# Eight homes for probabilities, own rows normalised in a chain of their own, identity products on TensorE during the load, and a new order

**Trace summary.** One profiled execution on the slowest core, in us unless ns is written; L12 is line 12 of the kernel. 1 busy time (PEld: TensorE's weight loads), 2 busy tenths in 40 slices (PEclk: granted clock), 3 DMA queues, 4 the chain that ended last, 5 costly groups with the idle time before them and its releaser, 6 DMA issues.

```text
span 156.5 us, 2277 instructions; the slowest of 8 cores (153.1 to 156.5 us)
## 1 busy us (share of the span) xinstructions
PE 138.5 (88%) x718; PEld 90.5 (58%) x718; DVE 118.4 (76%) x283; ACT 75.8 (48%) x107; POOL 59.7 (38%) x59
## 2 busy tenths in 40 slices
PE   0019999988699999999999999999999999999982
PEld 0004677754668564856656834748678664795442
DVE  1285679988956999997758787988799468977941
ACT  3014797898245781240536760455365137553330
POOL 3001600008940299207581049999099920000000
PEclk9999999999857999999999999999999999999999
DMA  5799403007200112000000200011000000000000
GB/s 110 181 300 321 147 2 71 0 19 184 67 0 0 29 42 67 0 0 2 0 4 0 67 2 4 0 25 42 0 0 4 0 0 0 0 23 0 0 0 17
DMA packets 3757, 6.78 MB, mean 43 GB/s; under 512 B 665, under 2 KB 1314, under 8 KB 3746
## 3 DMA queue, kind: packets, MB, share of 16 engines
q1 hardware_dynamic: 3746, 6.64, 16.4%
HBM read 3.85 MB, written 0.13 MB: 25 GB/s over the span
## 4 chain that ended last, share of the span: by engine, by line
PE 65%; DVE 19%; ACT 7%; DMA 4%; issue 3%; SPq 0%; DVEq 0%
PE od L871 16%; PE st L858 10%; PE st L859 9%; DVE part L649 7%; PE free L810 6%; DMA x_sb<-in_x 4%; DVE junk L656 3%; PE od L895 3%; PE free L796 3%; PE free L880 2%; PE free L835 2%; PE od L810 2%; ACT xnT L442 2%; DVE k_hl L636 2%; PE free L788 2%
## 5 line engine op out<-in xcount | busy, mean ns | idle before, releaser
L424 POOL TENSOR_TENSOR acc<-acc,pT 128x1024 f32<-128x1024 f32 (+7 forms) x29 | 46.4, 1598 | 34.7 <-PE od L871 16.7
L508 ACT ACTIVATE pT<-st 128x1024 f32<-128x1024 f32 (+1 forms) x32 | 30.7, 973 | 41.6 <-PE st L859 38.2
L858 PE MATMUL st<-q_hh,k_hl 128*128 128x512 f32 (+4 forms) x96 | 33.3, 351 | 1.7 <-DVE q_lm L620 1.3
L859 PE MATMUL st<-q_lm,k_h 65*128 65x512 f32 (+4 forms) x96 | 31.2, 350 | 0.0
L871 PE MATMUL od<-pT,v_sb 128*64 128x512 f32 (+7 forms) x176 | 29.7, 466 | 0.0
L649 DVE TENSOR_REDUCE part<-free 128x1 f32<-128x512 f32 x30 | 20.2, 687 | 5.8 <-PE free L810 5.5
L810 PE MATMUL free<-k_hl,q_hh 128*128 128x512 f32 (+1 forms) x52 | 23.0, 463 | 0.9 <-ACT xnT L442 0.5
L858 PEld LDWEIGHTS st<-q_hh,k_hl 128*128 128x128 f32 x96 | 18.8, 196 | 8.4 <-issue 3.9
L859 PEld LDWEIGHTS st<-q_lm,k_h 65*128 65x128 f32 x96 | 18.8, 196 | 2.2
L871 PEld LDWEIGHTS od<-pT,v_sb 128*64 128x64 f32 x176 | 11.0, 136 | 13.3 <-issue 10.0
L705 DVE TENSOR_TENSOR acc<-acc,pT 128x1024 f32<-128x1024 f32 (+6 forms) x14 | 13.9, 996 | 3.9 <-PE od L871 2.9
(11 more groups left out here) (142 smaller groups left out, 197.8 us busy)
## 6 DMA issues: line engine op xcount, KB each, us to landing
k_h<-k_hl SPq DMA_DIRECT2D x16, 128.0 KB, 2.3
x_sb<-in_x SPq DMA_DIRECT2D x4, 256.0 KB, 7.9
w_sb<-in_w1b SPq DMA_DIRECT2D x1, 580.5 KB, 8.6
w_sb<-in_w SPq DMA_DIRECT2D x1, 576.0 KB
wq_sb<-in_wq SPq DMA_DIRECT2D x2, 256.0 KB, 7.7
wo_sb<-in_wo SPq DMA_DIRECT2D x1, 512.0 KB, 10.1
q_hh<-q_hh SPq DMA_DIRECT2D x2, 256.0 KB, 3.4
wkvg_sb<-in_wkvg SPq DMA_DIRECT2D x1, 264.0 KB, 6.6
```

Of the source, the lines that this page charges most:

```text
L424: pool.tensor_tensor(total, total, probs(u)[:, :, at:at + w], ALU.add).then_inc(pool_added, 1)
L508: nc.scalar.activation(probs(u)[:, :, lo:], st[u % 2][:, :, lo:], ACT.Exp, scale=SCALE).then_inc(exp_ready, 1)
L858: mm(dst, k_hl[:, kv, keys], q_hh[:, kv, cols], start=True, stop=False)
L859: last = mm(dst, k_h1[:, kv, keys], q_lm[:, kv, cols], start=False, stop=True)
```

**Starting point.**

| | before |
|---|---|
| time, median of 3 runs (lowest to highest) | 156.6 us (155.8 to 157.19) |
| the profiled execution's own time, and its span on core 0 | 158.29 us, 156.5 us |
| spans of the eight cores | 153.1 to 156.5 us |
| PE busy, in 718 products | 138.5 us (88%) |
| DVE busy | 118.4 us (76%) |
| ACT busy | 75.8 us (48%) |
| POOL busy | 59.7 us (38%) |
| idle time on ACT before the exponentials (L508), x32 | 41.6 us, mostly until PE's scores |
| chain that ended last | PE 65%, DVE 19%, ACT 7%, DMA 4%, issue 3% |

**Computes.**

```python
xn = layernorm(x)
q, k, v = xn @ Wq.T, xn @ Wk.T, xn @ Wv.T        # 16, 4 and 4 heads of 64
scores = einsum('bhqd,bhkd->bhqk', q, k) * 64**-0.5 + causal
attn = einsum('bhqk,bhkd->bhqd', softmax(scores), v) @ Wo.T
shared = gelu(xn @ sw1 + sb1) @ sw2 + sb2
combine = softmax(xn @ gate_w + gate_b), all but its 2 largest set to 0
routed = einsum('te,etd->td', combine, gelu(xn @ w1 + b1) @ w2 + b2)
out = x + attn + routed + shared
```

**Modification.**

`NP` becomes 8, while `pT` keeps six homes: the seventh is the tile of the query weights, the eighth the first 1024 columns of the tile of the experts' first weights. The layer norm's first part is split: own rows are part 0, chunk 0 is part 1, each with its own statistics and factors, so VectorE and ScalarE now do three parts and GpSimd the factors of the fourth. TensorE multiplies the identity with itself 18 times into bank 7 once the constants are there. `ORDER` is another list.

```diff
--- before.py
+++ after.py
@@ -31,10 +31,12 @@
 BIG = 3e38
 LN = 8
 XT = NO + NT
-LNCHUNKS = ((-1, 0), (1,), (2, 3))
-LNPARTS = (slice(0, NO + CH), slice(NO + CH, NO + 2 * CH), slice(NO + 2 * CH, XT))
-LNDVE = 2
-NP = 6
+LNCHUNKS = ((-1,), (0,), (1,), (2, 3))
+LNPARTS = (slice(0, NO), slice(NO, NO + CH), slice(NO + CH, NO + 2 * CH), slice(NO + 2 * CH, XT))
+LNDVE = 3
+NP = 8
+
+WARM = 18
 
 
 GROUPS = [(p, ch) for ch in range(HALVES) for p in range(PAIRS)]
@@ -109,22 +111,23 @@
 
 
 ORDER = events("""
-    L0 X-1 X0 L1 Q0.0 K0.0 Q0.1 I0.0 J0.0 Q0.2 Q0.3 M0.0.0.0 G X1 M0.1.0.0 M0.0.1.0 M0.1.1.0 F0 M0.0.2.0 K0.1
-    M0.1.2.0 F1 J0.1 F2 M0.0.3.0 M0.1.3.0 I0.1 M0.0.2.1 F3 M0.1.2.1 V0.0 M0.0.3.1 F4 M0.1.3.1 I0.2 I0.3 Q1.0 T
-    R0.0 R0.1 L2 Q1.1 K1.0 S0.0 S0.1 V0.1 V1.0 K1.1 V1.1 J1.0 I1.0 M1.0.0.0 I1.1 J1.1 S1.0 S1.1 M1.1.0.0
-    M1.0.1.0 S2.0 X2 M1.1.1.0 M1.0.2.0 M1.1.2.0 S2.1 M1.0.3.0 M1.1.3.0 S3.0 A0 X3 M1.0.2.1 S3.1 M1.1.2.1 S4.0
-    M1.0.3.1 S4.1 A1 M1.1.3.1 K0.2 A2 V2.0 P0 J0.2 C A3 R1.0 R1.1 A4 V2.1 K0.3 M2.0.4.0 J0.3 M2.1.4.0 S5.0 S5.1
...
+    L0 L1 X-1 Q0.0 L2 I0.0 X0 Q0.1 K0.0 J0.0 Q0.2 Q0.3 G M0.0.0.0 X1 M0.1.0.0 M0.0.1.0 M0.1.1.0 F0 M0.0.2.0
+    K0.1 M0.1.2.0 M0.0.3.0 F1 V0.0 J0.1 M0.1.3.0 F2 I0.1 M0.0.2.1 M0.1.2.1 F3 M0.0.3.1 I0.2 F4 M0.1.3.1 T I0.3
+    R0.0 R0.1 L3 Q1.0 Q1.1 K1.0 V0.1 I1.0 S0.0 V1.0 K1.1 S0.1 J1.0 S1.0 V1.1 I1.1 M1.0.0.0 J1.1 S1.1 S2.0
+    M1.1.0.0 S2.1 M1.0.1.0 X2 M1.1.1.0 M1.0.2.0 M1.1.2.0 M1.0.3.0 S3.0 M1.1.3.0 X3 M1.0.2.1 S3.1 A0 M1.1.2.1
+    S4.0 M1.0.3.1 K0.2 A1 A2 A3 V2.0 M1.1.3.1 S4.1 P0 R1.0 J0.2 V2.1 C R1.1 A4 K0.3 M2.0.4.0 S5.0 M2.1.4.0 J0.3
+    S5.1 M2.0.5.0 A5 P1 P2 M2.1.5.0 M2.0.6.0 M2.1.6.0 P3 M2.0.7.0 M2.1.7.0 S6.0 M2.0.4.1 M2.1.4.1 S6.1 M2.0.5.1
...
 """)
 KINDS = {kind: [e for e in ORDER if e[0] == kind] for kind in {e[0] for e in ORDER}}
 assert ORDER.index(("O", PAIRS - 1)) < ORDER.index(("Y", 0)) < ORDER.index(("Y", 4)) < ORDER.index(("O", PAIRS))
@@ -196,7 +199,8 @@
         wk_sb, wv_sb = wkvg_sb[:, 0:KV * HD], wkvg_sb[:, KV * HD:2 * KV * HD]
         gw_sb, gb_sb = wkvg_sb[:, 2 * KV * HD:2 * KV * HD + E], wkvg_sb[:, 2 * KV * HD + E:]
         wo_sb = sb("wo_sb", [P, H // 2, D])
-        w1_sb = sb("w1_sb", [P, NE, D + 1])
+        w1_pad = sb("w1_sb", [P, NE * (D + 1)])
+        w1_sb = w1_pad[:, :].rearrange("p (e d) -> p e d", e=NE)
         w2_sb = sb("w2_sb", [P, NE, D])
         b2_sb = sb("b2_sb", [NE, D])
 
@@ -237,7 +241,7 @@
         hT = sb("hT", [P, NE, OWN])
 
 
-        pT = sb("pT", [P, NP, 2, W])
+        pT = sb("pT", [P, NP - 2, 2, W])
         acc = sb("acc", [P, 2, 2, W])
         guess, minus, on = (sb(n, [P, W]) for n in ("guess", "minus", "on"))
 
@@ -308,7 +312,12 @@
         def probs(u):
 
             g = STEPS[u][0]
-            return acc[:, g % 2] if u in FIRST else pT[:, RING.index(u) % NP]
+            if u in FIRST:
+                return acc[:, g % 2]
+            n = RING.index(u) % NP
+            if n < NP - 2:
+                return pT[:, n]
+            return wq_sb[:, :, :] if n == NP - 2 else w1_pad[:, 0:2 * W].rearrange("p (e c) -> p e c", e=2)
 
         def ready(u):
 
@@ -390,7 +399,7 @@
             normalise(1)
 
 
-            tiles = LNPARTS[2]
+            tiles = LNPARTS[LNDVE]
             pool.wait_ge(ln_step, LN * LNDVE + 2)
             pool.tensor_scalar(vare[:, tiles], mv[:, tiles, 1], EPS, None, ALU.add).then_inc(ln_pool, 1)
             pool.wait_ge(ln_pool, 1)
@@ -602,6 +611,7 @@
                         factors(k)
                     if k == 0:
                         normalise(range(NO), xno)
+                    if k == 1:
                         normalise(chunk(0), x_sb[:, NO:NO + CH, :])
                 if kind == "I":
 
@@ -742,6 +752,8 @@
         def _(pe):
             mm = nc.tensor.matmul
             pe.wait_ge(consts, 8)
+            for _ in range(WARM):
+                mm(all_banks[7][:, 0:P], ident[:, :], ident[:, :], start=True, stop=True)
             for e in ORDER:
                 kind = e[0]
```

More of the change, by code:

```diff
@@ L117 @@
[L117 to L126, removed]
@@ L127 @@
-    S33.1 S34.0 S34.1 B31 P27 P28 P29 P30 P31 A32 S35.0 B32 S35.1 P32 D3 A33 P33 B33 A34 B34 A35 N3 P34 P35 O3
+    L0 L1 X-1 Q0.0 L2 I0.0 X0 Q0.1 K0.0 J0.0 Q0.2 Q0.3 G M0.0.0.0 X1 M0.1.0.0 M0.0.1.0 M0.1.1.0 F0 M0.0.2.0
+    K0.1 M0.1.2.0 M0.0.3.0 F1 V0.0 J0.1 M0.1.3.0 F2 I0.1 M0.0.2.1 M0.1.2.1 F3 M0.0.3.1 I0.2 F4 M0.1.3.1 T I0.3
+    R0.0 R0.1 L3 Q1.0 Q1.1 K1.0 V0.1 I1.0 S0.0 V1.0 K1.1 S0.1 J1.0 S1.0 V1.1 I1.1 M1.0.0.0 J1.1 S1.1 S2.0
+    M1.1.0.0 S2.1 M1.0.1.0 X2 M1.1.1.0 M1.0.2.0 M1.1.2.0 M1.0.3.0 S3.0 M1.1.3.0 X3 M1.0.2.1 S3.1 A0 M1.1.2.1
@@ new lines @@
+    S4.0 M1.0.3.1 K0.2 A1 A2 A3 V2.0 M1.1.3.1 S4.1 P0 R1.0 J0.2 V2.1 C R1.1 A4 K0.3 M2.0.4.0 S5.0 M2.1.4.0 J0.3
+    S5.1 M2.0.5.0 A5 P1 P2 M2.1.5.0 M2.0.6.0 M2.1.6.0 P3 M2.0.7.0 M2.1.7.0 S6.0 M2.0.4.1 M2.1.4.1 S6.1 M2.0.5.1
+    M2.1.5.1 S7.0 M2.0.6.1 A6 V3.0 M2.1.6.1 M2.0.7.1 M2.1.7.1 M2.0.4.2 P4 M2.1.4.2 S7.1 M2.0.5.2 M2.1.5.2 A7
+    S8.0 M2.0.6.2 S8.1 S9.0 M2.1.6.2 P5 M2.0.7.2 S9.1 M2.1.7.2 M2.0.6.3 P6 A8 M2.1.6.3 V3.1 M2.0.7.3 P7
+    M2.1.7.3 P8 R2.0 R2.1 P9 A9 D0 M3.0.4.0 S10.0 S10.1 S11.0 N0 K1.2 M3.1.4.0 S11.1 J1.2 S12.0 S12.1 O0
@@ new lines @@
+    M3.0.5.0 S13.0 S13.1 M3.1.5.0 M3.0.6.0 S14.0 S14.1 M3.1.6.0 M3.0.7.0 P10 M3.1.7.0 D1 P11 M3.0.4.1 N1 P12
+    P13 S15.0 S15.1 M3.1.4.1 M3.0.5.1 S16.0 O1 M3.1.5.1 S16.1 M3.0.6.1 M3.1.6.1 S17.0 M3.0.7.1 S17.1 K1.3
+    M3.1.7.1 M3.0.4.2 P14 J1.3 P15 M3.1.4.2 S18.0 M3.0.5.2 S18.1 M3.1.5.2 S19.0 M3.0.6.2 M3.1.6.2 S19.1
+    M3.0.7.2 S20.0 M3.1.7.2 A18 S20.1 M3.0.6.3 S21.0 M3.1.6.3 S21.1 M3.0.7.3 A19 M3.1.7.3 P16 P17 A20 P18 R3.0
+    R3.1 S22.0 S22.1 Y0 S23.0 S23.1 Y1 S24.0 S24.1 S25.0 Y2 S25.1 A21 A22 P19 B24 P20 P21 P22 P23 P24 S26.0 B25
@@ L128 @@
+    S26.1 B26 S27.0 Y3 S27.1 B27 S28.0 B28 S28.1 P25 P26 D2 S29.0 S29.1 S30.0 S30.1 N2 B29 B30 Y4 S31.0 S31.1
+    A31 S32.0 S32.1 O2 A32 B31 S33.0 S33.1 S34.0 S34.1 P27 S35.0 B32 A33 S35.1 P28 P29 B33 P30 P31 A34 A35 B34
+    N3 D3 P32 P33 P34 P35 O3
 """)
```

**Predicted.** The prediction took TensorE to bound the kernel from about 57 us on. Of 2.1 us at the front 1.6 come through, plus 0.5 us in the middle: 2.1 off 156.6, so 154.5 us, between 152.4 and 156.8.

**Outcome.** The kernel now needs 2.4% less time.

The changed kernel took 153.22 us (median of 4 runs, 152.9 to 153.67) against 156.63 us before in the same comparison: a ratio of 0.9762 with a 95% interval of 0.9729 to 0.9794, so 2.4% faster.

What follows compares the result with a forecast made beforehand.

Steps and rivals of the forecast that it cites:

- TensorE bounds the kernel from 57 us on: From 57 to 85 us TensorE is busy 27.87 of 28 us, so gains must come from the front or small middle gaps.
- Own rows in a chain of their own: At the front, own rows' statistics and normalisation run while chunk 0 is on its way, taking about 0.7 us off the path.
- The identity products save 0.95 us: At the front, a warmed TensorE saves 0.95 us on the first eight query products and some 0.5 us on transposes.
- Of the 2.1 us at the front 1.6 come through: ScalarE's and VectorE's chunk 1 work, put earlier, gives back some 0.5 us of the front's gain, leaving 1.6 us.
- Homes and order together return 0.5 us in the middle: TensorE idles 2.0 us from 38 to 57 us; two more probability homes and the order might return 0.5 us.
- The order's part of the same 0.5 us: The new order's undivided share of the 0.5 us that homes and order might return from 38 to 57 us.
- The way to the other side: VectorE late around 24 to 57 us costs 2 us, group ends 1.5: 158.0 us; slower by over 1% had 0.08.

**Why the prediction came true, and which of its steps did not.**

The forecast was 154.5 us, between 152.4 and 156.8; it took 153.22 us. The direction and the range held, but the sum got there by terms that were not the ones that worked, so that the number came so near is in good part luck.

The main cause of the measured gain is the new order of events, and in it the 14 events that TensorE reaches at 30 to 36 us; it needs the eight homes for probabilities with it, as with six the new order took 155.67 us (0.991). With the old order and everything else of the change the kernel took 156.72 us, 0.997 [0.993, 1.001] of before. With the old order up to 30 us and the new one behind it, it took 152.84 us (0.972 of before); with the old one up to 36 us it took 155.93 us (0.994), and only the 14 events lie between those two. Two things are in that.

First, the clock. The prediction had a row in hand with 0.82 granted from 38 to 57 us, and made no term of it. On six of eight cores of the profiled execution TensorE fell to half its clock, 1.2 GHz, behind a gap at 36 to 40 us (2.1 to 2.3 of 4 us busy) and stayed there for about 7 us. Over 25 timed executions such cores took 155.0 us, others 153.5, and as the time is the slowest core's, one of them set it in 24 of 25 executions. In the changed kernel TensorE is busy 3.75 of 4 us there on cores without a fall, and what falls remain come at 28 us, last 3.5 us and cost 1.0 us (151.1 against 150.1). The Trainium skill, "TensorE: Matmul & The Clock Gate", section "What's actually happening", says that the array's clock is gated by how busy the engine has been of late, and knows the same two levels; the falls behind the least busy stretch agree with it. But the gap doesn't settle it: a core of the kernel before that was busy 2.16 of 4 us from 36.5 to 40.5 us kept 1.00. And with the old order up to 30 us and the new one behind it no core of 32 fell, though on the eight of its trace TensorE's emptiest 4 us behind 30 us are 2.2 to 2.4 us busy. That the 14 events keep the long fall away is measured; that they do it by filling the gap is not shown.

Second, cores without such a stretch became 3.4 us faster, 153.5 to 150.1 us. On two such cores of each profiled execution the first maximum product came 1.6 to 2.0 us earlier, the way from there to the first product with the experts' second weights fell from about 95.2 to 93.9 us, and the rest from about 40.3 to 40.1. Here the prediction's terms can be checked one by one:

- TensorE bounds the kernel from 57 us on, so the gain comes from the front and the middle: true. From 57 to 85 us it is busy 27.47 of 28 us (27.87 before).
- Own rows in a chain of their own take 0.7 us off the path: wrong. It was read from one core, on which chunk 0 landed at 7.03 us; on the other seven its statistics had started between 3.75 and 5.75 us. Now they wait for the own rows' chain and start at 5.7 to 6.3 us, so the normalisation of chunk 0 ends no earlier on most cores. With the chain the cores start more alike: first maximum products at 15.9 to 16.3 us, where they came at 15.1 to 18.5 (medians 16.2 and 17.1), though one core of another run whose chunk 0 landed late still had its own at 19.2. The chain was not removed by itself; with it and eight homes, but in the old order, cores without a stretch took 151.3 us against 151.4 with the identity products alone.
- The identity products save 0.95 us on the first query products and 0.5 us on transposes: right in size (0.90 and 0.7 us), wrong in what it is worth. Alone in the kernel before they took 2.1 us off the cores without a stretch, and left the time at 0.999 [0.995, 1.003] of before, since cores with half clock from 38 to 49 us then took 155.5 us. In the new order leaving them out changed nothing (153.11 us): there the early query products run, slowly, while chunk 0 is still being normalised.
- Of the 2.1 us at the front 1.6 come through, as the chain of copies and subtractions at 24 to 30 us gives some back: no loss is seen on cores without a stretch, which ended 3.2 to 3.6 us earlier for a start 1.6 to 2.0 us earlier.
- Homes and order together return 0.5 us in the middle, the homes' part: mis-sized and misplaced. Without them the new order takes 155.67 us, 2.4 us more, and all of it in the last group, where six homes make an exponential wait 3.2 us for value products and 1.9 us for a sum; in the old order nothing is seen of them (151.3 against 151.4 us on cores without a stretch). Order and homes are one change: with six homes the new order is no faster from the first maximum product to the end (136.2 us) than the old one (135.6), with eight it takes 134.0.
- The order's part of the same 0.5 us: this is the term that failed most. The order is worth 3.5 us (156.72 to 153.22; 3.3 by the ratios 0.997 and 0.976), 1.2 on cores without a stretch and the rest by the clock, to which the sum gave no term.
- The way to the other side, VectorE late at 24 to 57 us by 2 us, did happen in part: TensorE is busy only 2.2 of 4 us from 24 to 28 us, against 3.6 to 4.0 before. The old start of the order without that gap gave 152.84 us against 153.22, a difference within the noise, and no core with half clock.

What stays open is what decides on which cores the clock falls, and for how long: cores of one execution with like timelines differ, and a stretch lasted from 3.5 to 10 us. It stays open too whether the identity products make falls likelier: long stretches stood on 31 of 64 cores with them alone and on 54 of 200 before. Nor was the start of the order taken apart further than at 30 and 36 us.

**What to carry to other kernels.**

Look at every core's mean clock and span before costing a change: where the time is the slowest core's, a fall to half clock on some cores can swallow a real gain on all the others (2.1 us here), and a term for it belongs in the sum. A gap in TensorE's work in a dense kernel costs its own length, and all mid-kernel falls seen at 28 and at 38 to 42 us came behind one, so look there first; here a bank that a late VectorE subtraction still read was the longest wait in it (1.27 us). Look for the emptiest stretch wherever it starts, as fixed stretches can cut a gap in two and hide it. Buffers and order have to be tried together: the change with the old order gained 0.3%, which can't be told from nothing, with the new order and six homes 0.9%, with both 2.4%.

**What the runs showed of the hardware.**

- The granted clock in the profile reads 1.00 also where the first products of the kernel take nearly twice as long: eight query products took 1.98 us after a start from idle and 1.08 us behind the identity products, both at 1.00; two transposes took 0.66 and 0.38 us. In the kernel with the old order up to 36 us one core's chunk 0 landed late and TensorE stood for 4.30 us behind the identity products; there the granted clock was 0.58 from 13 to 16 us, and the same eight products, from 13.48 us on, took 1.98 us again. The Trainium skill's page "TensorE: Matmul & The Clock Gate", section "What's actually happening", describes such slow first products as the clock's warm-up; by that, these durations tell the clock where the granted clock's column does not.
- Warming TensorE early did not protect it: with identity products from 2.13 us on, but in the old order, cores still fell to 0.50 at 37 us and stayed there up to 10 us, four of eight in the profiled execution.
- In the kernel after all eight cores ran f32 products from 57 to 147 us, busy 88.6 to 89.5 of 90 us, at a granted clock of 1.00, and the lower level in mid-kernel was always 0.50.
